# GpSimd's context rest, made one batch further ahead and put between two scatters, in a cross-attention and top-2 expert kernel

### What does this kernel compute?

```
x = x + LN(att(LN(x), ctx) + LN(x))          # att: q (k^T v) by heads, no softmax
t = LN(x)
w = softmax(t @ gate_w.T); (w1, w2), (e1, e2) = top_k(w, 2)
x = x + w1*relu(t @ We[e1].T + be[e1]) + w2*relu(t @ We[e2].T + be[e2])
```

### What was edited?

GpSimd makes `c_rest` of batches 0 and 1 ahead of the steps; in step s it makes that of batch s+2 in place of s+1, after the two scatters of the first tile of batch s-3 and ahead of those of the second, where before it stood ahead of `x_beta`. In the last three steps there is none left to make, and in the first three there are no scatters around it.

```diff
             context_rest(Batch(None, 0))
+            context_rest(Batch(None, 1))
 
             def step(s):
                 p = s - 1
                 if p.exists():
                     pool.wait_ge(s_x1, p.times(NT, NT))
-                if (s + 1).exists():
-                    context_rest(s + 1)
                 if s.exists():
...
                     settle(pool, s_passed[1])
-                    for t in range(NT):
-                        for k in range(2):
-                            pool.indirect_dma_start(
-                                out=bins[k], in_=rows[k][:, f.buf(4), t, :],
-                                out_offset=bass.IndirectOffsetOnAxis(ap=pos[:, f.buf(2), t, k:k + 1], axis=0),
-                                in_offset=None).then_inc(s_row[f.buf(4)], 16)
+                for t in range(NT):
+                    for k in range(2) if f.exists() else ():
+                        pool.indirect_dma_start(
+                            out=bins[k], in_=rows[k][:, f.buf(4), t, :],
+                            out_offset=bass.IndirectOffsetOnAxis(ap=pos[:, f.buf(2), t, k:k + 1], axis=0),
+                            in_offset=None).then_inc(s_row[f.buf(4)], 16)
+                    if t == 0 and (s + 2).exists():
+                        context_rest(s + 2)
```

### Where does the old version spend its time?

One profiled execution on the slowest core, in us unless ns is written; L12 is line 12 of the kernel. 1 busy time (PEld: TensorE's weight loads), 2 busy tenths in 40 slices (PEclk: granted clock), 3 DMA queues, 4 the chain that ended last, 5 costly groups with the idle time before them and its releaser, 6 DMA issues.

```text
span 1059.5 us, 23686 instructions
## 1 busy us (share of the span) xinstructions
PE 818.2 (77%) x5731; PEld 688.6 (65%) x5732; DVE 769.4 (73%) x2790; ACT 623.5 (59%) x1786; POOL 793.6 (75%) x831
## 2 busy tenths in 40 slices
PE   4779999899889999898950898988796667666630
PEld 3558777777677777776740798877685556655620
DVE  4789999999989999999971698877754444444410
ACT  4758788788878878888841588766522222222210
POOL 5687777777777777777772577777768888888886
PEclk9989999999999999999975999999999999999985
DMA  6337743333333333333225767666668888888865
GB/s 193 126 133 241 247 126 116 110 124 116 108 110 120 117 108 124 119 106 114 90 80 163 249 209 214 203 203 201 199 171 143 143 143 145 141 142 141 133 72 59
DMA packets 117486, 153.59 MB, mean 145 GB/s; under 512 B 17830, under 2 KB 94121, under 8 KB 117417
## 3 DMA queue, kind: packets, MB, share of 16 engines
q0 software_dynamic: 39936, 71.86, 29.6%
q1 hardware_dynamic: 76332, 79.99, 26.1%
q10 hardware_dynamic: 1152, 1.07, 0.4%
HBM read 68.29 MB, written 84.57 MB: 144 GB/s over the span
## 4 chain that ended last, share of the span: by engine, by line
DVE 26%; issue 22%; POOL 22%; PE 11%; DMA 7%; ACT 7%; SPq 3%; POOLq 1%; DVEq 1%; ACTq 1%
POOL out_rows L580 17%; DMA out_rows<-xh,put_at 5%; DVE st L929 4%; POOL bins L566 3%; DVE both_rows L1030 3%; DVE st L1049 2%; DVE att L1004 2%; DVE mv L934 2%; DVE both_rows L943 2%; DVE scaled L1017 1%; PE ps_h2t L727 1%; PE ps_ht L727 1%; DVE top_i L973 1%; ACT both_rows L809 1%; PE ps_q L749 1%
## 5 line engine op out<-in xcount | busy, mean ns | idle before, releaser
L580 POOL DMA_INDIRECT out_rows<-xh,put_at x288 | 371.5, 1290 | 117.4 <-issue 71.6
L566 POOL DMA_INDIRECT bins<-both_rows,pos x256 | 248.3, 970 | 116.6 <-issue 52.3
L649 PE MATMUL ps_q<-h_t,wq 128*128 128x256 f32 x512 | 134.0, 384 | 7.7 <-ACT h_t L833 7.7
L890 ACT ACTIVATE xh<-ps_q,row_in 128x256 f32<-128x256 f32 x144 | 60.5, 471 | 130.4 <-DMA out_rows<-xh,put_at 119.3
L1187 DVE COPY put_at<-row_in 128x2 int32<-128x2 int32 x144 | 24.8, 172 | 138.4 <-ACT xh L890 138.4
L748 PE MATMUL ps_q<-we_head,row_head 128*128 x288 | 94.8, 329 | 24.8 <-DVE row_rest L1180 24.6
L649 PEld LDWEIGHTS ps_q<-h_t,wq 128*128 128x128 f32 x512 | 92.4, 192 | 26.1 <-issue 6.8
L809 ACT ACTIVATE both_rows<-both_rows 128x256 f32<-128x256 f32 x128 | 69.9, 593 | 45.8 <-DVE both_rows L943 45.8
L879 ACT ACTIVATE row_in<-row_in 128x256 f32<-128x256 f32 x144 | 78.3, 597 | 29.0 <-DMA row_in<-bins 29.0
L671 PEld LDWEIGHTS ps_mg<-wg,h_t 128*128 128x128 f32 x512 | 64.8, 198 | 34.2 <-ACT h_t L839 33.6
L540 POOL TENSOR_TENSOR x_beta<-xh,beta_sb 128x512 f32<-128x512 f32 x64 | 82.5, 1289 | 0.0
(11 more groups left out here) (155 smaller groups left out, 2606.3 us busy)
## 6 DMA issues: line engine op xcount, KB each, us to landing
row_in<-bins SPq DMA_DIRECT2D x288, 130.0 KB
xh<-in_x SPq DMA_DIRECT2D x64, 256.0 KB, 2.7
c_sb<-in_ctx_t SPq DMA_DIRECT2D x64, 120.0 KB
out_rows<-xh,put_at POOLq DMA_INDIRECT x288, 3.8
we<-in_we_t SPq DMA_DIRECT2D x8, 512.0 KB, 7.4
bins<-both_rows,pos POOLq DMA_INDIRECT x256
bins<-row_in SPq DMA_DIRECT2D x4, 520.0 KB, 4.4
bins<-second_pads SPq DMA_DIRECT2D x4, 520.0 KB, 4.6
```

What stands on the lines that cost most here:

```text
L566: pool.indirect_dma_start(out=bins[k], in_=rows[k][:, f.buf(4), t, :], out_offset=bass.IndirectOffsetOnAxis(ap=pos[:, f.buf(2), t, k:k + 1 ...
L580: pool.indirect_dma_start(out=out, in_=y[:, t, :], out_offset=bass.IndirectOffsetOnAxis(ap=put_at[:, t:t + 1], axis=0), in_offset=None, co ...
L649: mm = pe.matmul(ps_q[dc][:, 0:S], wq[:, c, dc * P:(dc + 1) * P], h_t[:, c, :, :], start=(c == 0), stop=(c == KC - 1))
L890: a = act.activation(y[:, 2 * j + t, :], ps_y[j % YB][:, t, :], ACT.Relu, scale=row_in[:, 2 * j + t, k * ROW + W_COL:k * ROW + W_COL + 1])
```

### How long did it take before?

| what | value |
|---|---|
| time, median of 3 | 1058.9 us (1058.64 to 1061.64) |
| profiled execution: its time, its span | 1061.31 us, 1059.5 us |
| busy over the span: TensorE, VectorE, ScalarE, GpSimd | 77%, 73%, 59%, 75% |
| busy in 260 to 360 us, of 100 us | TensorE 90.26, VectorE 95.82, ScalarE 81.62, GpSimd 75.48 us |
| GpSimd's scatters to the bins (L566) | 256, mean 970 ns, idle before them 116.6 us in all |
| GpSimd's c_rest (L525) | 64, median 699 ns |

### Faster or slower?

Change in run time: +0.54%.

The changed kernel takes 1064.87 us (median of 12 runs, 1061.22 to 1067.37) against 1058.77 us (12 runs): a ratio of 1.0054, 95% interval 1.0039 to 1.0069. It is slower by about 5.7 us (0.54%; the medians lie 6.1 us apart). Busy shares hardly moved (GpSimd 75% both times, VectorE 73% to 74%).

The account below looks back on a forecast made before the run. GpSimd's full list was taken to bound the dense stage, its period staying 7.9 us; 0.65 us from one early `c_rest` and some 1.5 us of TensorE's waits made 2 us less: 1057 us, range 1042 to 1074.

Parts of the forecast that it names:

- GpSimd's serial list: Dense stage, until about 565 us: GpSimd is full, 7.91 us a step without waiting for another engine; the change removes nothing.
- The feared extra cost of a scatter behind a tensor operation: Third scatter, behind `c_rest`: gap 0.84 us instead of the expected 0.30, adding 32 us over 59 steps, 1091 us; slower 0.28.
- The gain of 2 us at the start: Before GpSimd fills up: one `c_rest` already done (0.65 us), plus some 1.5 us of TensorE's early waits.
- TensorE's waits for `c_rest`: Before 200 us, 8.8 us of waits go in small part, some 1.5 us; later ones are off GpSimd's path, paying little.
- moves, and the 1.2 us of slack should hold it: VectorE's small operation L943 stands still under `x_beta` (1.34 us); that stall moves, and x1's 1.2 us of slack absorbs it.

### Why was the prediction wrong?

The prediction was 1057 us, 2 us faster; the kernel became about 5.7 us slower.

**What held.** GpSimd's serial list sets the step of the dense stage, and its work stayed the same: 7.87 us in an undisturbed step against 7.89. The feared extra cost of a scatter behind a tensor operation did not come: the gap behind `c_rest` is 0.17 us, against 0.30 behind a scatter. The gain of 2 us at the start was 2.47 us in the traces, but 1.75 of it is one step that took 9.46 us in the trace before and 7.82 us in another run without the change; with a loop of one trip the changed kernel was only 0.29 us ahead at that point. So it is not shown. TensorE's waits for `c_rest`, from which 1.5 us of it was to come, are gone in the trace (8.8 us of them before 200 us), but no gain in time can be put down to that.

**The step that failed** is that VectorE's stall under `x_beta` "moves, and the 1.2 us of slack should hold it". Slack is the time by which x1, for which GpSimd's step waits, is ready ahead of that wait. The stall moved, and took slack with it. In these traces the two engines' tensor operations hold each other up: VectorE's bin positions (four values a lane, two inputs) took 1.19 us under `x_beta` instead of 0.15, and GpSimd's `c_rest` about 0.95 us beside VectorE's scaling instead of 0.70. Before, `c_rest` lay between x1 and `x_beta`; in that time VectorE did its statistics, the bin positions and more, and met `x_beta` only at a late operation. From the end of that stall to the next x1 it needed 4.70 us. After, `x_beta` comes first and stops VectorE at the positions, for 1.19 us; from there to the next x1 it is 6.08 us. With GpSimd's own work in the loop that is 0.65 + 1.31 + 4.70 = 6.66 us before and 1.28 + 6.08 = 7.36 us after, of a step of 7.9: of x1's slack 1.22 us became 0.44. With `c_rest` two batches ahead but back ahead of `x_beta`, the slack was about 1.2 us and the positions took 0.21 us.

**The main cause of the loss: the new order of GpSimd's tensor operations against VectorE's leaves the undisturbed step alone and makes disturbances dearer.** From step 15 to the end of the dense stage the changed kernel lost 6.40 us in the traces, in two forms:

- VectorE stands still for 2 us when its loop of eight steps jumps back. Before, such a step cost 8.33 us, five times; after, 9.42, 8.95, 7.89, 8.93 and 9.32 us, since x1 and the positions, now stopped by `x_beta`, both come late for GpSimd. That is 2.84 us. Another 1.88 us went in five steps that lie four steps away from these (16, 24, 40, 48 and 56): there VectorE pauses for only 0.23 to 0.25 us, in both kernels; with 1.22 us of slack that cost GpSimd nothing, with 0.44 us `x_beta` waited 0.46 to 0.48 us for x1. The pauses did not grow (the five long ones 9.6 us in all before, 9.2 after). With a loop of one trip in both kernels, which has no jumps back, those ten steps lost 0.88 us instead of 4.72. Of the whole time the loss was then 3.5 us (1061.09 against 1057.62 us) instead of 5.7; that fall is about as large as its noise, so the single steps are the firmer evidence. The kernel before showed the same weakness: with the positions made ahead of x1, which leaves x1 0.9 us of slack, it took 1062.93 us, 0.41% more, nearly all of it in pause steps of 8.8 to 9.4 us; there the pauses were also longer (12.5 us), so that run doesn't show the slack alone.
- GpSimd itself stands still for 2 us twice in the stage. VectorE then gets ahead, and its scaling, which has two inputs, meets `c_rest` between the scatters: `c_rest` takes about 0.95 us instead of 0.70, and the step is about 8.19 us instead of 7.89 for three to eight more steps. This was 2.08 us in the traces, GpSimd's pause steps included. With one trip the slow steps went on for longer, and they are nearly all of what that pair of traces still lost, 3.95 us (2.5 us in steps 32 to 41, 1.4 in the last six).

**What it was not.** Not the gap at the scatters, which shrank. What the place between the scatters costs by itself is not shown: with `c_rest` right behind `x_beta` and nothing between the scatters, the steps from 16 to 63 lost 5.65 us, as against 6.02, but in another form, with undisturbed steps of 8.0 to 8.2 us and scatters of 1.00 us on the mean instead of 0.97. And it was not the positions alone: made early in the changed kernel they were out of the way (0.18 us), but then the two scalings met `c_rest` (1.42 us for them, 0.90 for it), and the kernel took 1068.29 us.

**Where the choice of place mattered.** `c_rest` needs `c_head`, and that has two buffers, so the one for two batches on must wait until a buffer is free. With `c_rest` two batches ahead in the old place GpSimd waited 9.49 us for `c_head` in step 0 and up to 1.2 us in each pause step, and the kernel took 1079.16 us. Between the scatters no such wait is left behind the first 23 us of the trace (3.0 us up to there).

What stays open: the exact split of the 5.7 us. The two traces are 3.93 us apart at the end of the dense stage and only 2.1 us over the whole span, since the second stage, whose code is the same, was 1.8 us shorter in the changed kernel's; over all traces of this case it varies by more than 3 us. Open is also why the small pauses of 0.23 us, which cost more than they last, bring `onehot` (VectorE's marks of a token's experts) to 0.72 to 0.76 us instead of 0.21 in those steps; a scatter lies beside it each time.

### What carries over to other kernels?

Where operations of two engines hold each other up, the length of one engine's list is not enough: draw which operation of the one lies on which of the other, and work out the loop from one engine's stall to its next result, before and after. A slack that is read off a steady step may come from the very order that the change gives up; ask what it absorbs (jumps back in loops, late loads), since those steps show the loss first. And work made further ahead can wait longer for its own inputs: look at the first steps, where the buffers are not free yet.

### What was not expected of the hardware?

A jump back in VectorE's loop cost 1.7 to 2.0 us of standing still in the steady stage before and after (2.2 to 2.7 us with the positions made ahead of x1), and none of that was left with a loop of one trip; GpSimd's two pauses of 2.0 us were there with one trip too, so they are not jumps.

A two-input operation of VectorE can also be slow beside a scatter: in step 16 of the changed kernel the one-hot rows (64 values a lane) took 0.72 us, from 156.05 to 156.77, with a scatter at 155.66 to 156.62, where 0.21 us is usual; the same happened in eight more steps. In "SBUF — State Buffer", section "Who interferes with whom", the Trainium skill infers that descriptor generation and such an operation don't contend. This trace does not bear that out for this one, while x1, also of two inputs, ran beside scatters at full speed (0.87 us for both tiles). In the slow steps of the changed kernel with one trip the second scaling took 0.92 us, from 342.54 to 343.46, where 0.48 is usual, and ended 0.42 us after the scatter did at 343.04, as if that had held it up; what decides was not tried.

One kernel ran at two paces in one trace, 7.88 and 8.19 us a step, each for several steps on end, with the same instructions in the same order. The slow one came each time behind a pause of GpSimd that let VectorE get ahead (1.73 us of slack instead of 0.44); what keeps it up was read from the traces and not tried.
